# Two sample buffers, another order ahead of the sampling stage, and position spreads of 128 partitions

### What is the reference?

```python
# per image: x (56, 56, 64); G = 16 groups of 4 channels, P = 9 points
xl   = layer_norm(x)
xp   = xl @ inp_w.T + inp_b                              # what is sampled
x1   = depthwise_conv3x3(xl) + dw_b
off  = (x1 @ off_w.T + off_b).reshape(H, W, G, P, 2)     # positions
m    = softmax((x1 @ mask_w.T + mask_b).reshape(H, W, G, P))
loc  = regular 3x3 grid around each token + off
samp[token, g, c] = sum over p of m[token, g, p] * bilinear(xp[.., g, c], loc[token, g, p])
y    = x + samp @ out_w.T + out_b
y    = y + mlp(layer_norm(y))
t    = y + attention(layer_norm(y))                      # over the 8 images of a position
out  = t + top2_mixture_of_experts(layer_norm(t))
```

### What was edited?

`samp` gets two buffers, by the parity of the block; `collect` of a block's first group waits for the store of two blocks earlier, where the second group's collection used to wait for the store of the block before. `ab` gets 128 partitions, and each spread writes all 128 (readers still take 112). The loads of the token stage's weights and input move from the start into the second and third block. The early part has another order: the table's first three pieces are made ahead of the positions, straight from PSUM by ScalarE instead of by copies of VectorE, the ring has 6 banks in place of 2 there, and the mask's exponential and the y hats of the first step come ahead of the last table pieces. GpSimd makes 10 taps ahead of the steps instead of all 18 of the second block, and the positions of the next block are made some groups later.

```diff
         mask = sb("mask", [LT, 2 * NLT, GP])
-        ab = sb("ab", [KH, 2, P * TB])
+        ab = sb("ab", [LT, 2, P * TB])
         dy = sb("dy", [LT, 2, NLT * P * RY])
         hy = sb("hy", [LT, 2, NLT, P, RY])
         acc = sb("acc", [LT, 2, NLT, CG])
         zeros = sb("zeros", [LT, NLT, CG])
-        samp = sb("samp", [LT, NLT, C])
+        samp = sb("samp", [LT, 2, NLT, C])
         with ExitStack() as early:
...
         pool_taps = [(half, k) for t in range(1, NBLK) for half in convs(t) for k in range(P)]
-        TAPS_PER_GROUP = 2
+        TAPS_PER_GROUP, FIRST_TAPS, EARLY_TAPS = 2, 8, 10
         def taps_until(t):
             return sum(P * len(convs(n)) for n in range(1, t + 1))
-        assert all(taps_until(t + 1) <= taps_until(1) + TAPS_PER_GROUP * (t * G + 1) for t in range(1, NBLK - 1))
+        assert all(taps_until(t + 1) <= EARLY_TAPS + TAPS_PER_GROUP * (t * G + 5) for t in range(NBLK - 1))
         def at_half(t):
             if t + 1 == NBLK:
                 return {}
-            return {3 + k: ("pos", k) for k in range(4)} | {18 + l: ("tok", l) for l in range(tiles(t + 1))}
-        def third(v, u, k):
-            return v[:, u % 2, 3 * k * TB:3 * (k * TB + block_tokens(u // G))]
+            return {9 + k: ("pos", k) for k in range(4)} | {18 + l: ("tok", l) for l in range(tiles(t + 1))}
+        def third(v, u, k, parts=KH):
+            return v[0:parts, u % 2, 3 * k * TB:3 * (k * TB + block_tokens(u // G))]
         GROUPS = NBLK * G
-        early_order = [*(("rows", a) for a in range(5)), *(("pos", k) for k in range(4)), ("rows", 5), ("rows", 6),
-                       ("table", 0), ("table", 1), *(("tok", l) for l in range(tiles(0))), *(("table", a) for a in range(2, BPI))]
+        early_order = [*(("rows", a) for a in range(3)), *(("table", a) for a in range(3)), *(("pos", k) for k in range(4)),
+                       ("rows", 3), ("rows", 4), *(("tok", l) for l in range(tiles(0))), ("rows", 5), ("rows", 6),
+                       *(("table", a) for a in range(3, BPI))]
+        EARLY_BANKS = 6
         sequence = [(None, *x) for x in early_order]
...
         def bank(t, *item):
+            if t is None:
+                i, k = divmod(use(t, *item) % EARLY_BANKS, 3)
+                return t_ps[:, i, 4 * k:4 * (k + 1)].rearrange("q s y -> q (s y)")
             return ring[:, use(t, *item) % 2]
...
                 src = px_dram[pb, g // 8:g // 8 + 1, first * n:(first + 3) * n]
-                sp.dma_start(third(ab, u, k), src.to_broadcast([KH, 3 * n])).then_inc(s_sp[u % 2][k], 16)
+                sp.dma_start(third(ab, u, k, LT), src.to_broadcast([LT, 3 * n])).then_inc(s_sp[u % 2][k], 16)
             store_px(0)
             for u in range(2):
                 for k in range(3):
                     spread(u, k)
-            for dst, name in tokens_in.weights:
+            def load_weight(i):
+                dst, name = tokens_in.weights[i]
                 sp.dma_start(flat(dst[:]), d[name]).then_inc(tokens_in.consts_loaded, 16)
-            for b in range(NTB):
+            def load_x(b):
                 m, first = rows_of(b), first_column(b)
...
             def store_samples(t):
-                sp.wait_ge(s_add, t * G + (G + 1))
+                sp.wait_ge(s_add, (t + 1) * G)
                 m = tile_tokens(t)
                 sp.dma_start(samp_dram[block_start(t):block_start(t + 1)].rearrange("(l p) c -> p l c", p=m),
-                             samp[0:m, 0:tiles(t)]).then_inc(s_store, 16)
+                             samp[0:m, t % 2, 0:tiles(t)]).then_inc(s_store, 16)
             for u in range(GROUPS):
                 t, g = divmod(u, G)
                 for k in range(3 if u + 2 < GROUPS else 0):
                     spread(u + 2, k)
-                if g == 8 and t + 1 < NBLK:
+                if g == 9 and t + 1 < NBLK:
                     store_px(t + 1)
-                if g == 2 and t >= 1:
+                if t == 1 and g % 2 == 1 and g // 2 < len(tokens_in.weights):
+                    load_weight(g // 2)
+                if t == 2 and g % 2 == 1 and g // 2 < NTB:
+                    load_x(g // 2)
+                if g == 3 and t >= 1:
                     store_samples(t - 1)
-                if g == 4 and t >= 2:
+                if g == 6 and t >= 2:
                     sp.wait_ge(s_store, 16 * (t + 1))
...
             def fill(n):
-                wait(pe, s_free, n - 1)
+                wait(pe, s_free, n - EARLY_BANKS + 1 if n < len(early_order) else n - 1)
             def rows(a):
...
             def table(a):
-                pe.wait_ge(s_z, a + 1)
+                if a < 3:
+                    pe.wait_ge(s_free, use(None, "rows", a) + 1)
+                else:
+                    pe.wait_ge(s_z, a - 2)
                 fill(use(None, "table", a))
...
                     tokens(0, None, k)
+            pe.wait_ge(s_free, len(early_order))
             for t in range(NBLK):
...
                                              scale=vec[:, 0:1], bias=vec[:, 1:2])
+                i.then_inc(s_pad if a < 3 else s_free, 1)
+            def first_z_rows(a):
+                src = bank(None, "rows", a)[0:C, 0:PIECE].rearrange("c (h y x) -> c h y x", h=2, x=W)
+                if a == 0:
+                    nc.scalar.activation(z[0:C, HALF, 0, :], src[:, 1, 0], ACT.Identity, scale=vec[:, 0:1], bias=vec[:, 1:2])
+                for h in range(2):
+                    i = nc.scalar.activation(z[0:C, a * PR:(a + 1) * PR, h, :], src[:, h], ACT.Identity,
+                                             scale=vec[:, 0:1], bias=vec[:, 1:2])
                 i.then_inc(s_free, 1)
...
             act.wait_ge(s_const, CONSTS)
-            act.wait_ge(s_zero, 5)
+            act.wait_ge(s_zero, 6)
             for kind, k in early_order:
-                if (kind, k) == ("rows", 3):
-                    sqrt(1)
-                if kind == "rows":
+                if kind == "rows" and k < 3:
+                    pad_rows(k)
+                    if k == 2:
+                        sqrt(1)
+                        for a in range(3):
+                            first_z_rows(a)
+                elif kind == "rows":
                     pad_rows(k)
...
                     tok_out(0, None, k)
-            mask_exp(0)
-            for k in range(3):
-                dx_abs(0, k)
+                if (kind, k) == ("rows", BPI - 1):
+                    mask_exp(0)
+                elif (kind, k) == ("table", 3):
+                    dy_abs(0)
+                    dy_hat(0)
+                elif (kind, k) == ("table", 4):
+                    dx_abs(0, 0)
+                elif (kind, k) == ("table", 5):
+                    dx_abs(0, 1)
+            dx_abs(0, 2)
             last_third(0)
-            dy_abs(0)
-            dy_hat(0)
             for k in range(3):
...
                     k = V.tensor_copy(z[0:C, a * PR:(a + 1) * PR, h, :], xpad[0:C, row:row + PR, 1:W + 1])
-                if a == 0:
-                    for h in range(2):
-                        k = V.tensor_copy(z[0:C, HALF, h, :], xpad[0:C, 1 + (h + 1) * HALF, 1:W + 1])
                 k.then_inc(s_z, 1)
             def positions(pb, t, part):
                 s = pb * PXS
                 if part == 0:
+                    dve.wait_ge(s_free, use(t, "pos", 1) + 1)
+                    V.tensor_scalar(px_raw[:], px_raw[:], -1.0, float(W), ALU.max, ALU.min).then_inc(s_pc, 1)
                     dve.wait_ge(s_free, use(t, "pos", 3) + 1)
                     V.tensor_scalar(lower_half[:], py_raw[:], float(HALF), None, ALU.is_ge).then_inc(s_pc, 1)
-                    V.tensor_scalar(px_raw[:], px_raw[:], -1.0, float(W), ALU.max, ALU.min).then_inc(s_pc, 1)
                 elif part == 1:
                     dve.wait_ge(s_pc, s + 2)
                     V.scalar_tensor_tensor(px_raw[:], lower_half[:], -FAR, px_raw[:], ALU.mult, ALU.add).then_inc(s_xf, 1)
                 else:
-                    dve.wait_ge(s_pc, s + 1)
+                    dve.wait_ge(s_pc, s + 2)
                     V.scalar_tensor_tensor(y_half[:], lower_half[:], -float(HALF), py_raw[:], ALU.mult, ALU.add).then_inc(s_yin, 1)
...
             dve.wait_ge(s_const, CONSTS)
-            dve.wait_ge(s_zero, 5)
+            dve.wait_ge(s_zero, 6)
             first_taps()
             scales(1)
             for a in range(3, BPI):
                 normalized(a)
-            for a in range(5):
-                z_rows(a)
             for part in range(3):
                 positions(0, None, part)
+            z_rows(3)
+            z_rows(4)
+            mask_max(0, None)
+            mask_shift(0)
             z_rows(5)
             z_rows(6)
-            mask_max(0, None)
-            mask_shift(0)
             mask_sum(0)
...
                             continue
-                        if share(t, l) == 2 and 3 <= g < 6:
-                            positions(t + 1, t, g - 3)
```

(33 more changed lines are left out.)

### Where does the old version spend its time?

The page is one execution under the profiler, slowest core; times in us unless marked ns, Lnnn a source line. Parts: engine busy times, 40 slices in busy tenths (PEclk is TensorE's granted clock), DMA queues, the critical chain, the costliest instruction groups (busy, mean ns, idle before and its releaser), DMA issues. The chain is left out here.

```text
span 1450.9 us, 26127 instructions; the slowest of 8 cores (1437.4 to 1450.9 us)
## 1 busy us (share of the span) xinstructions
PE 1257.7 (87%) x9236; PEld 1021.9 (70%) x9236; DVE 1146.7 (79%) x4107; ACT 1046.1 (72%) x1087; POOL 707.3 (49%) x871
## 2 busy tenths in 40 slices
PE   4688988998889888999799989989949799977998
PEld 2678977998789878998789879979947333323433
DVE  7469988899699969998799959979946478775653
ACT  2678978798688868896889768979823577763543
POOL 3679967777577534543454435445425233310000
PEclk9979999999899999999899979989976699996998
DMA  1958886788668767988688648979610000000000
GB/s 30 209 145 218 225 218 172 223 222 219 169 187 240 211 188 194 238 224 215 170 225 224 192 140 231 236 183 250 167 36 1 1 1 1 1 1 0 8 5 12
DMA packets 63594, 211.53 MB, mean 146 GB/s; under 512 B 23625, under 2 KB 25539, under 8 KB 63459
## 3 DMA queue, kind: packets, MB, share of 16 engines
q1 hardware_dynamic: 63464, 209.87, 54.3%
HBM read 206.43 MB, written 3.41 MB: 145 GB/s over the span
## 5 line engine op out<-in xcount | busy, mean ns | idle before, releaser
L494 PE MATMUL t_ps<-tab,hx 112*124 112x116 f32 (+1 forms) x7200 | 869.4, 282 | 112.7 <-DVE acc L801 98.2
L494 PEld LDWEIGHTS t_ps<-tab,hx 112*124 112x124 f32 (+1 forms) x7200 | 839.4, 195 | 153.6 <-DVE acc L801 133.9
L801 DVE CUSTOM_DVE_ANT_0 t_ps<-t_ps,hy 124x261 f32<-124x261 f32 (+1 forms) x1600 | 636.8, 459 | 79.9 <-PE t_ps L494 79.6
L592 ACT ACTIVATE ab<-ab,hat_bias 112x1488 f32<-112x1488 f32 (+1 forms) x336 | 460.5, 1405 | 43.9 <-DMA ab<-px_dram 42.7
L842 POOL TENSOR_TENSOR dy<-iota_y,py 128x522 f32<-128x522 f32 x224 | 220.9, 986 | 315.7 <-DVE hx L758 315.7
L758 DVE TENSOR_SCALAR hx<-ab 112x1488 f32<-112x1488 f32 (+1 forms) x224 | 210.2, 939 | 56.9 <-POOL hy L863 56.9
L801 DVE DVE_READ_ACCUMULATOR2_ANT acc<- 124x1 f32 (+1 forms) x1600 | 222.3, 139 | 0.0
L863 POOL TENSOR_TENSOR hy<-dy,mask 128x522 f32<-128x522 f32 x224 | 212.8, 971 | 11.2 <-issue 9.2
L600 ACT ACTIVATE hx<-ab 112x1488 f32<-112x1488 f32 (+1 forms) x112 | 147.0, 1312 | 18.0 <-PE t_ps L494 17.8
L582 ACT ACTIVATE dy<-dy 128x1044 f32<-128x1044 f32 (+1 forms) x112 | 108.7, 971 | 55.0 <-POOL dy L842 54.7
L1354 ACT ACTIVATE e<-s_ps 128x1024 f32<-128x1024 f32 x98 | 95.0, 1021 | 42.4 <-PE s_ps L1110 42.4
(11 more groups left out here) (159 smaller groups left out, 941.1 us busy)
## 6 DMA issues: line engine op xcount, KB each, us to landing
ab<-px_dram SPq DMA_DIRECT2D x192, 651.0 KB, 6.8
ab<-px_dram SPq DMA_DIRECT2D x144, 504.0 KB, 5.9
px_dram<-px_raw SPq DMA_DIRECT2D x4, 279.0 KB
x_in<-in_x_dram SPq DMA_DIRECT2D x6, 128.0 KB, 5.5
s_in<-samp_dram SPq DMA_DIRECT2D x6, 128.0 KB, 6.2
out_dram<-o_sb SPq DMA_DIRECT2D x6, 128.0 KB, 2.0
px_dram<-px_raw SPq DMA_DIRECT2D x3, 216.0 KB
w<-in_w_dram SPq DMA_DIRECT2D x1, 512.0 KB
```

Of the source, the lines that this page charges most:

```text
L494: i = nc.tensor.matmul(t_ps[0:m, n % 2, p, 0:YC], hx[:, g % 2, first:first + m], tab[:, g * YC:(g + 1) * YC], start=True, stop=True)
L592: nc.scalar.activation(v, v, ACT.Abs, bias=hat_bias[:, 0:1]).then_inc(s_ab, 1)
L801: i = V.tensor_tensor_reduce(out=tv, in0=tv, in1=hy[0:m, g % 2, l], scale=1.0, scalar=0.0, op0=ALU.mult, op1=ALU.add, accum_out=acc[0:m, g ...
```

### How long did it take before?

| | |
|---|---|
| time, median of 3 runs | 1453.62 us (1452.62 to 1454.98) |
| profiled execution, its own time | 1452.67 us |
| its span on the slowest core | 1450.9 us (cores: 1437.4 to 1450.9) |
| busy: PE, VectorE (DVE), ScalarE (ACT), GpSimd (POOL) | 87%, 79%, 72%, 49% |
| first and last spread issued | 39.1 and 1033.6 us |
| first instruction of VectorE on `t_ps` | 59.79 us |

### What was expected?

The prediction took VectorE as setting the pace where the change acts. Its terms, 44.4 + 12 - 9 = 47 us off 1453.6, gave 1406 us, range 1385 to 1430.

### Faster or slower?

Run time went down by 4.8%.

The changed kernel takes 1382.85 us (median of 4 runs, 1381.31 to 1384.95), against 1453.17 us for the kernel before in the same measurement. The ratio is 0.9515 with a 95% interval of 0.9499 to 0.9531: 70 us less, where the forecast was 47 less with a range that ended at 1385. It is faster, by more than was forecast.

The account below looks back on a forecast made before the run.

Parts of the forecast that it names:

- The main cause: Block boundaries: with two sample buffers GpSimd waits for an earlier block's store, so nearly all of VectorE's 44.4 us of stops go.
- the price of a stop: VectorE's six stops for late y weights at block boundaries: counted as 44.4 us off, nothing added for the restart.
- The start: Kernel start: the new order moves y weights and exponential ahead, saving 12 us of some 20 us of VectorE stops.
- The larger spreads: Spreads of 128 partitions for 112, 8/7 of the bytes: 6 us over the two last blocks, 9 us in all.
- The ceiling of 278 GB/s: Spread transfers: fastest slice moved 250 GB/s at nine tenths or more busy, so at most some 278 GB/s.
- the strongest case against the gain: Spreads: if eight cores together get only 220 GB/s, 8/7 of the bytes eats the gain, 1460 us; chance of slower 0.06.

### Why the prediction had the cause right and the size too small

**The main cause.** The gain comes from the second sample buffer. Added alone to the kernel before, it took the time from 1450.1 to 1391.3 us, 58.8 us less; taken out of the changed kernel, with the store issued where it was before, it put 0.9515 of the time before (1382.9 us) back to 0.9954 (1443.4 us). In the kernel before, GpSimd waited 61.8 us, once per block boundary, until the store of the last block had landed, made the next y weights late by that, and so stopped VectorE, the pacing engine, six times for 44.4 us in all. With two buffers these waits are not in the trace. This step of the prediction held.

**The step that failed: the price of a stop.** The prediction counted only the stop itself, 44.4 us. The edit alone brought 58.8 us, because VectorE also waits for TensorE behind the stop: from 125 to 1050 us it did so for 68.8 us in the kernel before and for 56.6 us with two buffers alone, so the term was 44.4 + 12.2 = 56.6 us by the traces of the slowest cores. The line of the kernel before, below the one of TensorE's longer wait for VectorE:

```profile
...
PE t_ps L494 <- DVE acc L801: 85.5, 65, 8.5
DVE t_ps L801 <- PE t_ps L494: 68.8, 112, 2.8
```

The fifth stop of the kernel before, the extreme case, shows it most plainly. Windows of 8 us from the kernel before (columns: window, length, busy time and count of PE, PEld, DVE, ACT, POOL, granted clock, DMA share, GB/s):

```profile
833.00:841.00 8.00, 6.18 (x48) 5.37 (x47) 2.40 (x12) 1.73 (x3) 0.94 (x3) 1.00 0.65 164
841.00:849.00 8.00, 4.11 (x19) 4.12 (x20) 4.51 (x18) 6.48 (x7) 4.97 (x7) 0.50 0.50 147
849.00:857.00 8.00, 8.00 (x32) 6.60 (x31) 4.54 (x18) 5.79 (x7) 1.70 (x3) 0.50 0.37 113
857.00:865.00 8.00, 8.00 (x54) 8.00 (x54) 4.21 (x18) 5.37 (x7) 1.80 (x3) 0.72 0.57 147
865.00:873.00 8.00, 6.92 (x60) 6.65 (x60) 7.82 (x29) 6.02 (x6) 4.42 (x5) 1.00 0.58 177
```

TensorE stood idle 5.7 us in the stop and came back at a granted clock of 0.50, the lower of its two levels (1.2 GHz). From 849 to 865 us it was busy all the time and VectorE only 4.2 to 4.5 us of 8. VectorE's rows in the same stretch (start, length, then the wait in brackets):

```profile
842.50 0.76 DVE L758 TENSOR_SCALAR hx<-ab 112x1152 f32<-112x1152 f32 x1 [6.92 <-POOL hy L863]
849.12 0.44 DVE L801 CUSTOM_DVE_ANT_0 t_ps<-t_ps,hy 128x261 f32<-128x261 f32 x1 [2.10 <-PE t_ps L494]
854.22 0.44 DVE L801 CUSTOM_DVE_ANT_0 t_ps<-t_ps,hy 128x261 f32<-128x261 f32 x1 [2.83 <-PE t_ps L494]
859.32 0.44 DVE L801 CUSTOM_DVE_ANT_0 t_ps<-t_ps,hy 128x261 f32<-128x261 f32 x1 [2.83 <-PE t_ps L494]
862.45 0.44 DVE L801 CUSTOM_DVE_ANT_0 t_ps<-t_ps,hy 128x261 f32<-128x261 f32 x1 [1.47 <-PE t_ps L494]
```

Behind the stop of 6.92 us stand 9.2 us of waits for TensorE (2.10 + 2.83 + 2.83 + 1.47). Up to the next boundary they come to 12.4 us, where two buffers alone leave 5.3 in the same stretch, so this one boundary cost some 14 us. In the kernel before, TensorE also makes the positions of the next block in just these groups; a pair of those matmuls took 1.49 us at the low clock and 0.81 us at the high one. The Trainium skill, in "TensorE: Matmul & The Clock Gate", section "What's actually happening", says that the default state is the throttled one and that activity releases it; the fall to 0.50 after the idle stretch agrees with that, and TensorE worked again from 844.9 us on, still at 0.50 until about 861 us.

**What stays open there.** That the low clock is the cause of these waits is read from the rows of the kernel before, and they are not spread evenly. As the mean of the eight cores, the waits for TensorE behind the six stops were longer than with two buffers alone by 0.7, 0.7, 1.1, 1.9, 4.6 and 2.5 us. The granted clock fell to 0.50 behind the first four as well, for some 4 to 8 us on the slowest core, and cost little there; most of it lies behind the last two, in blocks of three tiles. In the last block no positions are made, so its 2.5 us are not due to those matmuls.

In the changed kernel with one buffer, filling the stops with matmuls whose result nobody reads shortened VectorE's wait for TensorE by 6 us, but the time, 0.9942 of the kernel before against 0.9954 without filling, did not move clear of its intervals. The filling held the clock at 1.00 behind the first three stops, but in 18 of 24 cases not behind the last three, and longer stops and longer waits for x distances behind late spreads took back about 4 of the 6 us (means of the eight cores); why these grew was not tested. That kernel makes the positions some groups later, away from the stop. Filling the stops of the kernel before itself was not tried, so how the 12 us divide between clock and position matmuls is not settled.

**The start.** The prediction gave the new order at the start 12 us. The changed kernel with spreads of 112 partitions took 1375.5 us on the chip where two buffers alone took 1391.3, so everything else, the early order, the deferred loads and taps and the later positions, is worth 15.8 us together. In the traces VectorE's first work on the products starts at 56.2 instead of 59.8 us, and the two stops for late y weights near the start (12.5 us) have gone. These edits were not taken apart.

**The larger spreads.** The prediction charged 9 us for writing 128 partitions instead of 112. Alone in the kernel before they cost 7.6 us (1.0032 to 1.0072 of the time). In the changed kernel going back to 112 gave 0.9490 against 0.9515 of the kernel before, 3.6 us by the ratios and 7.3 by the medians, from separate measurements and with intervals that overlap. So the sign held, and the size was of the right order, but the way to it was not: in the kernel before most of the cost was that the store behind the spreads landed later and the stops grew, from 44.8 to 50.5 us as the mean of the eight cores (from 44.4 to 56.7 on the slowest). The changed kernel has no such stops; there the traces show VectorE's waits for x distances behind late spreads, 6.6 us in that mean against 0.9 with 112 partitions. The ceiling of 278 GB/s that the prediction took from the DMA engines' busy share was wrong as well, as slices of 290 GB/s were measured. Nor did eight cores together hold the rate at 220 GB/s, the strongest case against the gain: the slowest core of the changed kernel moved 216 to 290 GB/s in each full slice of the sampling stage.

**The sum.** Measured terms: 58.8 for the buffer, 15.8 for the rest of the reordering, less 3.6 to 7.6 for the spreads, is 67 to 71 us, and the change brought 70. The first two add up by construction to what the changed kernel with 112 partitions gained, so only the third is tested by this sum. The forecast of 47 us was short mainly by the 14 us between 44.4 and 58.8, and for the rest by the start and a charge for the spreads that was somewhat too high.

### What carries over to other kernels?

When a pacing engine stops at a boundary, price the restart as well as the stop, boundary by boundary, as here two of six held most of that price: look behind each stop for a lower granted clock and for waits on the engine that was idle, and at what work lies just there. A buffer that is read by a store needs a second copy where the next writer is on the path of the pacing engine; the store's time then no longer counts, nor does what delays it in its queue. A transfer that grows can cost through what is queued behind it, so its own waits do not show all of its price.

### What was not expected of the hardware?

On the slowest core of the kernel before, TensorE stayed at a granted clock of 0.50 from 849 to 857 us, a stretch in which its matmuls were busy the whole time; the mean of the next 8 us was 0.72, and only from 865 us on was it 1.00. On the seven other cores the clock from 849 to 857 us was 0.60 to 1.00. And the busy share of the DMA engines is no gauge of the rate they can reach: over the whole run the kernel before moved 209.9 MB on the spreads' queue in 54.3% of 16 engines' span of 1450.9 us, 266 GB/s while busy, the changed kernel 238.8 MB in 61.4% of 1383.2 us, 281 GB/s, and the changed kernel with 112 partitions 209.9 MB in 63.3% of 1373.4 us, 241 GB/s.
